# Row normalisation of three of four batches moved from DVE to ACT in a fused attention-and-experts kernel

## What was changed

The normalised tiles of batches 1 to 3 are written by an ACT activation (Identity, with scale and bias by row) in place of DVE's tensor_scalar; batch 0 stays on DVE and signals with a semaphore of its own. TURNS, the places of nearly all steps in all queues, is new.

```diff
+        xn0_ready = sem("xn0_ready")
...
@@ ACT
+            def norm(n, t):
+                if n == 0:
+                    return
+                X = NT * n + t
+                act.wait_ge(nb_ready, span_no(n, span_of(t)))
+                need(act, tx_done, X - 3)
+                need(act, gelu_done, X - 3)
+                nc.scalar.activation(xn_st[:, t % 4], x_sb[:, n, t], ACT.Identity, bias=nbias[:, n, t:t + 1],
+                                     scale=rstd[:, n, t:t + 1]).then_inc(xn_ready, 1)
+
             def gelu(n, t):
                 X = NT * n + t
-                act.wait_ge(xn_ready, X + 1)
+                if n == 0:
+                    act.wait_ge(xn0_ready, t + 1)
+                else:
+                    act.wait_ge(xn_ready, NT * (n - 1) + t + 1)
...
@@ DVE
             def norm(n, t):
+                if n:
+                    return
                 X = NT * n + t
...
                 ts(xn_st[:, t % 4], x_sb[:, n, t], rstd[:, n, t:t + 1], nbias[:, n, t:t + 1],
-                   ALU.mult, ALU.add).then_inc(xn_ready, 1)
+                   ALU.mult, ALU.add).then_inc(xn0_ready, 1)
...
@@ TensorE, transpose(n, t)
-                pe.wait_ge(xn_ready, X + 1)
+                if n == 0:
+                    pe.wait_ge(xn0_ready, t + 1)
+                else:
+                    pe.wait_ge(xn_ready, NT * (n - 1) + t + 1)
...
@@ TURNS (one number for each tile; of 35 changed tables one is shown)
-    norm=(10, 11, 15, 16, 19, 35, 37, 38, 72, 73, 74, 75, 76, 78, 79, 80, 134, 154, 166, 171, 178, 179, 186, 187,
-        206, 228, 245, 246, 247, 248, 250, 260),
+    norm=(10, 11, 14, 16, 19, 35, 36, 41, 45, 46, 47, 48, 51, 56, 60, 65, 84, 85, 95, 96, 108, 128, 129, 139, 163,
+        164, 166, 175, 185, 206, 209, 214),
```

More of the change, by code:

```diff
@@ L38 @@
     rows_turn=(2,),
-    rows_keep=(12,),
-    tap_max=(14,),
-    tap_turn=(4,),
+    rows_keep=(13,),
+    tap_max=(15,),
+    tap_turn=(5,),
     tap_top=(17,),
@@ L46 @@
     w1_turn=(9,),
-    w1_top=(23,),
+    w1_top=(22,),
     w1_spread=(10,),
-    w1_scale=(34,),
-    more_scale=(41,),
+    w1_scale=(32,),
+    more_scale=(37,),
     w1_high_a=(21,),
     w1_high_b=(22,),
[L53 to L61, removed]
+    w1_low_a=(39,),
+    w1_low_b=(40,),
+    w2_mean=(16,),
+    w2_max=(46,),
+    w2_turn=(22,),
+    w2_top=(51,),
@@ L62 @@
+    w2_spread=(24,),
+    w2_scale=(53,),
+    w2_high=(41,),
     w2_low=(16,),
-    ema_norm=(24,),
+    ema_norm=(21,),
     ema_pow=(3,),
[L65 to L70, removed]
-    norm=(10, 11, 15, 16, 19, 35, 37, 38, 72, 73, 74, 75, 76, 78, 79, 80, 134, 154, 166, 171, 178, 179, 186, 187,
-        206, 228, 245, 246, 247, 248, 250, 260),
@@ L73 @@
[L73 to L150, removed]
+    constants=(82,),
+    row_stats=(1, 2, 4, 5, 6, 9, 23, 24, 29, 31, 34, 42, 43, 44, 45, 63, 70, 72, 73, 75, 76, 78, 79, 80, 81, 94,
+        95, 96, 97, 100, 107, 108),
@@ new lines @@
+    variance=(3, 8, 26, 0, 0, 65, 0, 0, 88, 0, 0, 164),
+    invert=(1, 2, 4, 0, 0, 15, 0, 0, 22, 0, 0, 39),
+    shift=(7, 12, 33, 0, 0, 71, 0, 0, 98, 0, 0, 169),
+    norm=(10, 11, 14, 16, 19, 35, 36, 41, 45, 46, 47, 48, 51, 56, 60, 65, 84, 85, 95, 96, 108, 128, 129, 139, 163,
+        164, 166, 175, 185, 206, 209, 214),
+    transpose=(1, 3, 4, 7, 8, 11, 12, 15, 30, 33, 34, 35, 36, 37, 38, 50, 57, 69, 70, 74, 77, 82, 86, 90, 97, 108,
+        109, 114, 115, 116, 121, 122),
+    gelu=(1, 3, 4, 5, 6, 23, 25, 30, 49, 50, 55, 63, 74, 76, 82, 83, 92, 98, 99, 104, 118, 135, 137, 146, 165, 169,
+        172, 178, 187, 208, 211, 216),
@@ new lines @@
+    square=(7, 10, 13, 17, 18, 27, 28, 32, 52, 54, 62, 67, 77, 80, 89, 94, 100, 102, 103, 113, 121, 141, 143, 153,
+        167, 174, 176, 186, 193, 210, 218, 232),
+    keep_x=(2, 8, 9, 11, 12, 24, 26, 33, 53, 57, 58, 59, 61, 70, 78, 91, 111, 130, 131, 138, 145, 152, 159, 168,
+        180, 205, 207, 215, 220, 224, 228, 231),
+    bound_ss=(38, 57, 0, 116, 0, 166, 0, 230),
+    invert_ss=(7, 13, 0, 28, 0, 43, 0, 69),
+    tap0=(14, 15, 35, 36, 64, 69, 93, 97, 147, 149, 170, 171, 222, 223, 233, 247),
@@ new lines @@
+    tap1=(25, 27, 48, 52, 91, 92, 114, 121, 162, 168, 179, 197, 233, 244, 255, 263),
+    tap2=(28, 30, 50, 54, 101, 102, 118, 123, 165, 177, 186, 210, 238, 253, 257, 266),
+    mix_hi=(19, 20, 40, 44, 87, 88, 110, 116, 161, 182, 192, 217, 249, 253, 254, 264),
+    mix_lo=(5, 6, 12, 17, 26, 27, 29, 30, 47, 48, 52, 70, 74, 76, 77, 85),
+    unit_hi=(34, 37, 38, 39, 42, 75, 81, 90, 109, 112, 117, 119, 120, 132, 144, 151, 191, 194, 201, 219, 229, 234,
+        235, 239, 262, 265, 272, 280, 288, 289, 290, 297),
@@ new lines @@
+    unit_lo=(47, 49, 55, 68, 77, 99, 103, 111, 127, 129, 132, 133, 136, 147, 155, 163, 195, 203, 207, 218, 223,
+        228, 240, 249, 269, 283, 289, 297, 310, 315, 323, 342),
+    unit_turn=(16, 18, 19, 23, 27, 41, 42, 48, 58, 60, 62, 63, 65, 71, 76, 79, 100, 103, 107, 118, 124, 126, 127,
+        131, 147, 149, 154, 165, 171, 173, 174, 180),
+    unit=(8, 9, 10, 11, 14, 18, 19, 20, 105, 106, 107, 114, 115, 123, 124, 126, 179, 183, 184, 188, 190, 195, 203,
+        221, 243, 244, 245, 248, 260, 263, 269, 279),
@@ new lines @@
+    inv=(69, 122, 126, 193),
+    ema_dot=(56, 104, 142, 198),
+    ema_sum=(124, 201, 261, 354),
+    sim=(20, 25, 26, 29, 31, 32, 47, 49, 51, 53, 55, 59, 64, 66, 68, 80, 81, 83, 88, 91, 92, 96, 98, 101, 106, 110,
+        117, 123, 128, 138, 141, 145, 148, 150, 151, 153, 155, 162, 167, 170, 175, 178, 183, 193, 194, 196, 202,
+        205),
+    sim_max=(59, 61, 66, 74, 83, 84, 105, 110, 112, 120, 125, 128, 134, 135, 149, 157, 159, 161, 171, 175, 181,
+        188, 190, 200, 206, 215, 219, 222, 246, 251, 259, 265, 267, 270, 274, 277, 290, 291, 306, 309, 318, 328,
+        344, 347, 349, 352, 363, 366),
@@ new lines @@
+    familiar=(130, 204, 288, 367),
+    exponent=(31, 58, 93, 136),
+    gate=(138, 213, 300, 373),
+    router=(13, 40, 78, 84, 132, 137, 160, 184),
+    tanh=(29, 72, 148, 160, 241, 251, 276, 302),
+    keep_h8=(31, 73, 158, 202, 242, 268, 293, 303),
+    scores=(21, 46, 87, 94, 134, 140, 164, 186),
+    argmax=(56, 58, 60, 62, 64, 67, 104, 106, 109, 113, 115, 117, 170, 172, 176, 178, 180, 182, 185, 187, 189, 191,
+        196, 198, 241, 243, 245, 248, 252, 256, 262, 264, 268, 272, 278, 286, 292, 294, 295, 296, 298, 299, 332,
+        334, 336, 339, 341, 343),
@@ new lines @@
+    pick=(28, 54, 95, 105, 144, 161, 168, 192),
+    keep_pick=(43, 101, 177, 197, 255, 278, 282, 312),
+    hidden=(14, 17, 39, 43, 44, 45, 72, 75, 102, 111, 112, 113, 119, 120, 125, 130, 135, 157, 158, 159, 163, 177,
+        179, 181, 182, 185, 188, 189, 190, 200, 201, 203),
+    masked=(85, 86, 87, 90, 93, 137, 139, 141, 146, 156, 202, 205, 208, 212, 214, 217, 221, 225, 227, 232, 275,
+        279, 282, 285, 287, 311, 314, 319, 321, 324, 325, 326, 331, 337, 340, 355, 357, 361, 362, 364),
+    high=(66, 68, 71, 79, 86, 127, 133, 134, 142, 150, 204, 212, 213, 225, 226, 227, 230, 236, 237, 240, 267, 270,
+        273, 275, 277, 291, 294, 295, 298, 299, 300, 301, 304, 309, 311, 316, 317, 323, 324, 325),
@@ new lines @@
+    low=(21, 23, 24, 25, 32, 33, 35, 36, 60, 62, 64, 65, 66, 67, 68, 72, 87, 89, 91, 92, 104, 106, 107, 108, 110,
+        111, 116, 117, 125, 129, 130, 132),
+    low8=(89, 153, 211, 226, 280, 322, 335, 359),
+    expert=(52, 61, 67, 73, 85, 89, 93, 99, 129, 133, 136, 139, 143, 146, 152, 156, 166, 169, 172, 176, 187, 191,
+        195, 197, 199, 204, 206, 207, 208, 209, 210, 211),
+    residual=(119, 131, 140, 148, 167, 174, 184, 192, 231, 237, 242, 250, 258, 271, 276, 284, 301, 307, 312, 320,
+        338, 346, 350, 353, 358, 365, 368, 371, 374, 382, 385, 389),
@@ new lines @@
+    z_square=(122, 125, 136, 140, 162, 173, 181, 189, 238, 246, 250, 252, 256, 266, 271, 274, 281, 287, 292, 296,
+        310, 313, 314, 315, 318, 326, 327, 328, 329, 334, 335, 336),
+    z_var=(0, 0, 0, 151, 0, 0, 0, 194, 0, 0, 0, 254, 0, 0, 0, 293, 0, 0, 0, 327, 0, 0, 0, 356, 0, 0, 0, 372, 379,
+        386, 395, 396),
+    z_invert=(0, 0, 0, 34, 0, 0, 0, 51, 0, 0, 0, 75, 0, 0, 0, 94, 0, 0, 0, 109, 0, 0, 0, 124, 0, 0, 0, 139, 141,
+        147, 155, 158),
+    z_shift=(160, 199, 260, 303, 333, 360, 378, 0),
@@ new lines @@
+    affine=(154, 155, 156, 157, 196, 198, 199, 200, 257, 258, 259, 261, 283, 284, 285, 286, 305, 306, 307, 308,
+        319, 320, 321, 322, 330, 331, 332, 333, 0, 0, 0, 0),
+    times_gamma=(37, 38, 42, 46, 53, 54, 57, 61, 78, 79, 82, 86, 95, 96, 97, 101, 112, 113, 118, 119, 126, 127,
+        128, 131, 142, 143, 145, 148, 380, 387, 388, 392),
+    plus_beta=(40, 41, 44, 49, 55, 56, 59, 71, 80, 81, 84, 88, 98, 99, 100, 103, 114, 115, 120, 121, 133, 134, 135,
+        137, 144, 146, 149, 151, 152, 153, 156, 157),
@@ new lines @@
+    gated=(142, 143, 144, 145, 150, 152, 154, 158, 220, 224, 229, 234, 235, 236, 239, 247, 302, 304, 305, 308, 317,
+        329, 330, 345, 375, 376, 377, 381, 383, 384, 390, 391),
```

(8 more changed lines are left out.)

## What the kernel has to compute

```python
x = L0_attn_x                                  # (4, 1024, 256), fp32
xn = _layernorm(x, axis=-1)                    # no gamma, no beta
# branch 1
out = gelu(xn); u = out / max(|out|, 1e-12)
sim = u @ u.T, row t against rows before t; seq_sim = max over them (ema_sim for row 0)
novelty = exp(-tau * (w_seq * seq_sim + (1 - w_seq) * u @ ema))
attn = out * (1 - alpha + alpha * novelty)
# branch 2
xm = k0 * xn[t-1] + k1 * xn[t] + k2 * xn[t+1]
idx = argmax(tanh(xm @ Wo1 + bo1) @ Wo2 + bo2)
ffn = _layernorm(xn + (xm @ W1[idx] + b1[idx]) @ W2[idx] + b2[idx]) * gamma + beta
return x + attn + ffn
```

## Baseline

| | before |
|---|---|
| time of the profiled execution | 243.03 us |
| span, first to last instruction | 241.3 us |
| mean granted TensorE clock | 0.955 |
| PE (TensorE) busy | 196.1 us, 81% |
| DVE busy | 207.7 us, 86%, 514 instructions |
| ACT busy | 155.1 us, 64%, 405 instructions |
| POOL (GpSimd) busy | 164.2 us, 68%, 186 instructions |

### Its profile

One profiled execution on the slowest core, in us unless ns is written; L12 is line 12 of the kernel. 1 busy time (PEld: TensorE's weight loads), 2 busy tenths in 40 slices (PEclk: granted clock), 3 DMA queues, 4 the chain that ended last, 5 costly groups with the idle time before them and its releaser, 6 DMA issues.

```text
span 241.3 us, 4457 instructions
## 1 busy us (share of the span) xinstructions
PE 196.1 (81%) x1373; PEld 126.2 (52%) x1373; DVE 207.7 (86%) x514; ACT 155.1 (64%) x405; POOL 164.2 (68%) x186
## 2 busy tenths in 40 slices
PE   0531696879999999998479999999999999999520
PEld 0310244345468567753167666756766667675410
DVE  3589889989999997897999999996899897947883
ACT  0685967399766687977557899955664572742410
POOL 5126727915756479269985544899678678897995
PEclk9999999599999999999959999999999999999985
DMA  5988000400022000162500004000506104202013
GB/s 159 243 290 295 1 0 8 110 0 0 4 59 59 0 0 0 53 152 87 117 0 1 3 0 114 4 24 19 147 21 144 54 2 105 98 1 90 0 43 130
DMA packets 19207, 15.92 MB, mean 66 GB/s; under 512 B 4562, under 2 KB 19184, under 8 KB 19184
## 3 DMA queue, kind: packets, MB, share of 16 engines
q1 hardware_dynamic: 18000, 14.95, 22.4%
q10 hardware_dynamic: 1184, 0.68, 1.0%
HBM read 11.17 MB, written 4.46 MB: 65 GB/s over the span
## 4 chain that ended last, share of the span: by engine, by line
PE 39%; POOL 5%; DVE 4%; issue 2%; ACT 1%; POOLq 0%; DVEq 0%
PE hP L1370 11%; PE simP L1349 10%; PE yP L1414 4%; PE yP L1413 4%; PE yP L1415 4%; PE shortP L1389 2%; PE shortP L1323 2%; POOL z L711 1%; POOL z L721 1%; POOL zr L703 1%; PE yP L1410 1%; PE yP L1411 1%; POOL out_sb L729 1%; POOL novelty L691 1%; PE shortP L1334 1%
## 5 line engine op out<-in xcount | busy, mean ns | idle before, releaser
L1349 PE MATMUL simP<-uT 128*128 128x512 f16 (+3 forms) x288 | 58.9, 340 | 5.7 <-DVE uT L1072 5.6
L696 POOL TENSOR_TENSOR hl<-hm,hh 128x512 f16<-128x512 f32 x32 | 38.2, 1201 | 16.8 <-ACT hh L864 16.8
L1370 PE MATMUL hP<-xmT,w1h 128*128 128x512 f16 x160 | 42.0, 385 | 2.0 <-ACT h L848 1.1
L1349 PEld LDWEIGHTS simP<-uT 128*128 128x128 f16 x288 | 26.3, 101 | 24.1 <-DVE uT L1072 6.8
L1413 PE MATMUL yP<-w2h,hh 128*128 128x256 f16 x128 | 35.2, 275 | 0.0
L1414 PE MATMUL yP<-w2h,hl 128*128 128x256 f16 x128 | 35.2, 275 | 0.0
L1415 PE MATMUL yP<-w2l,hh 128*128 128x256 f16 x128 | 35.2, 275 | 0.0
L864 ACT CAST hh<-hm 128x512 f16<-128x512 f32 x32 | 19.7, 617 | 15.8 <-DVE hm L1172 15.5
L1312 PE MATMUL shortP<-ident,xn_st 128*128 128x128 f32 x64 | 14.1, 336 | 16.3 <-DVE xn_st L1060 16.2
L1172 DVE SCALAR_TENSOR_TENSOR hm<-hP,b1n,mask_sb 128x512 f32<-128x512 f32 x32 | 23.6, 744 | 4.2 <-PE hP L1370 4.1
L1102 DVE TENSOR_REDUCE smax<-simP 128x1 f32<-128x512 f32 (+3 forms) x48 | 26.0, 549 | 1.3 <-PE simP L1349 1.1
(11 more groups left out here) (178 smaller groups left out, 471.5 us busy)
## 6 DMA issues: line engine op xcount, KB each, us to landing
mask_sb<-onehots SPq DMA_DIRECT2D x16, 256.0 KB, 3.9
out<-out_sb SPq DMA_DIRECT2D x14, 256.0 KB, 2.2
x_sb<-in_L_attn_x SPq DMA_DIRECT2D x3, 1024.0 KB, 9.0
x_sb<-in_L_attn_x SPq DMA_DIRECT2D x4, 256.0 KB, 4.0
w1s<-in_L_ffn_W SPq DMA_DIRECT2D x2, 288.0 KB, 7.1
w2s<-in_L_ffn_W ACTq DMA_DIRECT2D x1, 512.0 KB
mask<-onehots SPq DMA_DIRECT2D x8, 64.0 KB, 3.8
tB<-onehots SPq DMA_DIRECT2D x16, 32.0 KB, 2.9
```

Of the source, the lines that this page charges most:

```text
L696: nc.gpsimd.tensor_tensor(hl[:, g, q - 1], hm[:, m % 4], hh[:, g, q - 1], ALU.subtract).then_inc(lo_done, 1)
L1349: last = mm(bank[:, 0:w], u[:, i * KD + k, t * P:(t + 1) * P], u[:, j * KD + k, lo * P:hi * P], start=(n == 0), stop=(n == len(terms) - 1))
L1370: last = mm(hP[H % 2][:, :], (w1h, w1l)[i][:, k, cols], xmT[:, b % 2, j * KD + k, g * GW:(g + 1) * GW], start=(n == 0), stop=(n == len(ter ...
```

## A guess before measuring

DVE's queue was taken to bound 30 to 150 us; a third of TensorE's 11.7 us idle time there, about 4 us, would return: 242.9 - 4 = 239.0 us, range 233.0 to 245.0.

## Timing with the edit

Run time went up by 1.2%.

The changed kernel takes 246.03 us (median of 4 runs, 244.01 to 247.62), the kernel before 243.22 us beside it (242.63 to 243.62). The ratio is 1.0117, with a 95% interval of 1.0069 to 1.0166: slower, by about 2.8 us. The profiled execution took 244.98 us.

What follows compares the result with a forecast made beforehand.

Steps and rivals of the forecast that it cites:

- DVE's queue bounds the stretch from 30 to 150 us: Between 30 and 150 us DVE, busy 111.6 of 120 us, was claimed to set the pace while TensorE idles 11.7 us.
- a third of TensorE's 11.7 idle us would come back: Between 30 and 150 us, the expected gain from relieving DVE: about 4 us of TensorE's idle time.
- The relief: Taking 24 of 32 normalisations off DVE: 9.8 us less there at the median duration, 13.4 us at the mean.
- Both now leave room: From 30 to 150 us ACT would reach about 104.9 us of work and DVE 98 to 102, neither full.
- one price: On ACT each moved normalisation, with scale and bias by row, takes 593 ns, 14.2 us more for all 24.
- the rival: Expert-stage casts wait in ACT's queue behind unfed normalisations, some 3 us net loss, 246 us; slower by over 0.5%: 0.21.
- from 150 us TensorE is nearly always busy: Behind 150 us TensorE itself was claimed to be nearly always busy, so no gain was expected there.
- the tail keeps its work: After the last similarity work, 220.3 to 241.3 us, the work was claimed to stay as it was.

## Looking back

### Why the prediction was wrong

I predicted 239.0 us with a range of 233.0 to 245.0; it took 246.03 us, and 243.22 us before.

**The main cause.** The normalisations left a queue whose time was hardly worth anything and moved into one that was full where they landed. In the stretch that holds the 24 activations, 44 to 121 us, ACT's busy time rose from 58.34 to 73.58 of 77 us, and TensorE's stayed at 69 us. With 5.1 us taken off the 24 activations (one column each in place of 256) the changed kernel fell from 1.0117 to 0.9992 of the time before; with 9.0 us more put on ACT in the same places it rose to 1.0249. That is 3.0 us for 5.1 and 3.2 us for 9.0, each uncertain by about half its size: ACT's time moves the end, and less than half of what ACT took on is enough to make up the whole 2.8 us of loss. It is no fixed price, as 13.6 us at either rate would have cost 5 to 8 us.

**The failed step: that DVE's queue bounds the stretch from 30 to 150 us and that a third of TensorE's 11.7 idle us would come back, 4 us.** It rested on DVE being busy for 111.6 of 120 us, and on TensorE's waits for normalised tiles, 16.2 us in the whole run, of which I put 8.4 down to the start. By the timeline of the kernel before, 15.3 of the 16.2 us lie before 24 us, where the change takes nothing off DVE, and only 0.9 us in the stretch. Other waits of TensorE for DVE there, 7.1 us, were for other steps, the longest of 3.94 us for a tile of the similarity product. Taking 8.1 us off DVE's normalisations in the kernel before, and charging no engine for it, gave 1.1 us (0.9954), and that wait stayed at 3.94 us. TensorE's work from 30 to 150 us was 108.3 us before the change and 107.45 after it: none of the 4 us came.

**The relief itself was partly mis-sized.** I took 9.8 to 13.4 us off DVE. The group did lose 13.6 us, but DVE's busy time fell by 7.3 us, in part because other DVE groups grew though their work is the same: eight small operations on `ohp` from 2.0 to 3.7 us, five on `ss_b` from 1.0 to 2.3.

**"Both now leave room" failed too, on an average.** The sum for ACT from 30 to 150 us was right: 104.9 us forecast, 103.8 measured (24.87 + 29.93 + 27.39 + 21.61). But I spread it over 120 us as though it were even. The new order starts the last normalisation at 120.5 us, where DVE had started it at 140.3, so the work was packed into 77 us, and from 60 to 90 us ACT had 0.07 us left.

**Right was one price, and half of the rival.** The activation costs 593 ns, as a row of the same form said. As the strongest way to the other side I had named 246 us, by ACT's casts for the expert stage waiting behind normalisations. The time came, and ACT had its part in it, but not by those casts: GpSimd's waits for two of them rose from 23.5 to 38.8 us, and they were 39.6 us in the run with ACT's normalisations cut short, in which the loss was gone.

**The new order costs behind 150 us, where I had looked for nothing.** I said that from 150 us TensorE is nearly always busy and that the tail keeps its work; it does, but in another order. In the profiled executions the changed kernel had 1.8 us less TensorE work left at 150 us than the kernel before, and then let TensorE stand idle for 17.3 us in place of 13.6: that is the 1.9 us by which its span is longer. This idle time goes with the order and not with ACT: it was 13.6 us in all three traces with the old order, and 16.7 to 18.3 us in all eight with the new one, 17.6 with ACT's normalisations cut short and 17.3 with more put on ACT. What goes with ACT is the work left at 150 us, 77.70 us in the kernel before: 74.76 with ACT relieved, 75.94 in the changed kernel, 79.09 with more on ACT. So the new order needs a lead at 150 us to pay for its idle time, and ACT's load eats into that lead. The sizes are rough, from one execution each, and those of the changed kernel alone lie 3.6 us apart.

**Which part of the order it is, is only half known.** From the last residual (the DVE step that adds an expert's output to its rows) to the end it took 11.5 us, in place of 9.0 before the change. With the old relative order of the last 35 us it took 8.9 us and the changed kernel 242.78 us (1.0022); but its last residual also came later, and TensorE was idle for 17.0 us behind 150 us all the same. With ACT shortened as well the ratio was 0.9965, which excludes neither two separate gains (0.990, uncertain by 0.7%) nor one and the same. Moving one DVE step out of the way of a wait of 2.77 us of TensorE at 216 us only shifted the waiting and gave 0.2%, inside the noise. By what chain ACT's delay at 44 to 121 us reaches the work left at 150 us stays open too.

**Neither half was a gain by itself, as I placed them.** With ACT's normalisations in the old order the kernel took 251.55 us (1.0378), with DVE's in the new order 254.42 us (1.0503). In both the 24 steps were put into an order that was made for the other engine, and nothing else was fitted to them. The order, in which 72 of the 83 tables differ and not 35, and the engine of the step belong together, and my sum had kept them apart.

### What to carry to other kernels

Before an operation is moved off a busy engine, price that engine's time: shorten the operation in place and see what the whole kernel gives back. Here 8.1 us less on an engine 93% busy gave 1.1 us. Then look at the receiving engine in the very stretch where the work will land, not over the whole run: 64% busy on the whole was 76% there before the move and 96% after it, and 9.0 us more on it brought the end 3.2 us later. And where a change comes with a new order of the queues, compare what is left to do and what is idle behind the stretch as well: here the loss showed only behind 150 us, where the last moved step had started at 120.5.

### What I had not expected of the hardware

Cutting a row activation from 256 columns to one cut its time only from 593 to 381 ns. The Trainium skill, "ScalarE: Activation LUTs", section "What ACT_TABLE_LOAD costs", gives 186 ns, and 93 ns more for each of scale and bias read from a tile, and 0.833 ns for each column. An estimate by that is 373 and 585 ns; the trace agrees within 8 ns.

Small DVE operations took longer while GpSimd was busy. The first step of `familiar`, 128x8 from two tiles, took 0.17 us in the kernel before, where GpSimd was idle (221.4 to 222.7 us), and 0.99 us after, where GpSimd was busy for 3.10 of 3.10 us (215.2 to 218.3). With `familiar` moved behind the residuals it ran while GpSimd waited, and took 0.16 us. The Trainium skill, "SBUF — State Buffer", section "Who interferes with whom", says that a DVE instruction with two SBUF inputs contends with a GpSimd instruction that reads SBUF. The three durations agree with that, and by it part of DVE's busy time would be waiting for GpSimd, which no move to ACT takes away; how large that part is, no run here shows. A step of the same five with a single tile as input, `seq<-seq,tau`, grew as well, from 0.23 to 0.66 us, which that sentence does not cover.
